# Cross-attention with a token branch on one core: the third transposed piece of x ahead of the first products, and the context's transposes grouped by row count

## The diff under test

`turn_x` for piece 2 is called in step 1, right behind piece 1 and ahead of the products of piece 0; step 2 turns nothing, and all later steps turn their piece as before. In `turn_ctx` the three transposes of 128 rows come first, then the three of 22 rows, then (as before) those of the 4 token rows.

```diff
+TURNED_AT = {0: (), 1: (1, 2), 2: (), GX: ()}
...
                 for c in range(CT):
                     turned(ps_s[:, 2, c * KEYS:c * KEYS + P], ctx_in[:, 0, c * P:(c + 1) * P])
+                for c in range(CT):
                     turned(ps_s[:, 2, c * KEYS + P:(c + 1) * KEYS], ctx_in[0:REM, 1, c * P:(c + 1) * P])
...
                 for m in range(GX + 1):
-                    if 0 < m < GX:
-                        i, kt = divmod(m, KT)
+                    for n in TURNED_AT.get(m, (m,)):
+                        i, kt = divmod(n, KT)
                         if kt == 0:
                             pe.wait_ge(xc_in[i % 2], 16 * (b * XC_LOADS + i // 2 + 1))
-                        if m == 1:
+                        if n == 1:
                             pe.wait_ge(vals_ready, VT_HALF * b + 2)
-                        piece_free(("x", m))
-                        turn_x(i % 2, kt, piece_bank[("x", m)], gx_turned)
+                        piece_free(("x", n))
+                        turn_x(i % 2, kt, piece_bank[("x", n)], gx_turned)
```

## The computation

```python
enc, ca = ctx[:, :150, :], ctx[:, 150:, :]
hs = mha(x @ Wq, enc @ Wk, enc @ Wv)                 # x attends to 150 keys
ca_q1 = einsum('btc,th->bch', ca, Wq_ca)[:, linspace_rows, :]
ca_hs1 = mha(ca_q1, x, x)                            # token queries attend to x
ca_hs2 = mha(ca_hs1 @ Wq, ca @ Wk_ca, ca @ Wv_ca)
out = (hs + ca_hs2) @ Wout + b_out + x
```

## The kernel as it stood

| | before |
|---|---|
| time, median of 3 runs | 1514.12 us (1513.77 to 1514.87) |
| the profiled execution's own time | 1514.71 us |
| its span in the profile | 1512.7 us |
| granted TensorE clock | 1.00 |
| TensorE busy | 1485.7 us, 98% |
| weight loads (PEld) busy | 1237.9 us, 82% |
| VectorE busy | 787.8 us, 52% |
| ScalarE busy | 665.7 us, 44% |
| chain that ended last | PE 93%, DVE 3%, ACT 1%, issue 1%, DMA 1% |

### Profiler output for the unedited kernel

How to read it: one execution, slowest core, us unless ns; L and a number is a source line. 1 busy time by engine, 2 the same in 40 slices (tenths; PEclk the granted TensorE clock), 3 DMA queues, 4 the chain that set the end, 5 groups by cost and what they waited for, 6 DMA issues and landing times.

```text
span 1512.7 us, 24716 instructions
## 1 busy us (share of the span) xinstructions
PE 1485.7 (98%) x10310; PEld 1237.9 (82%) x10310; DVE 787.8 (52%) x1596; ACT 665.7 (44%) x1391; POOL 2.8 (0%) x12
## 2 busy tenths in 40 slices
PE   7999999999999999999999999999999999999998
PEld 5764799999985489999997449999998745999998
DVE  6785535344478363443448815435345873453533
ACT  2558623233266852333335783324234577332322
POOL 0000000000000000000000000000000000000000
PEclk9999999999999999999999999999999999999999
DMA  6640011120252001140035100213005500121101
GB/s 240 229 158 1 7 58 67 61 107 27 105 195 96 1 21 52 58 159 19 28 136 195 57 1 20 96 49 133 10 36 171 172 36 2 35 88 51 62 18 44
DMA packets 46681, 117.28 MB, mean 78 GB/s; under 512 B 3661, under 2 KB 5317, under 8 KB 45019
## 3 DMA queue, kind: packets, MB, share of 16 engines
q1 hardware_dynamic: 37036, 93.91, 17.9%
q10 hardware_dynamic: 9535, 21.80, 3.8%
HBM read 77.33 MB, written 39.17 MB: 77 GB/s over the span
## 4 chain that ended last, share of the span: by engine, by line
PE 93%; DVE 3%; ACT 1%; issue 1%; DMA 1%; SPq 0%
PE ps_w L524 47%; PE ps_s L524 18%; PE ps_t L524 16%; PE ps_t L534 7%; PE ps_w L534 4%; DVE unit_max L1370 2%; ACT work L1170 1%; PE ps_s L534 1%; DMA xc<-in_L_xattn_Wv_ca_dram 0%; DMA xc<-in_x_dram 0%; DVE ca_mat L1386 0%; DVE ot L1483 0%; ACT ot L1153 0%; DVE z_norm L1440 0%; DVE work L1494 0%
## 5 line engine op out<-in xcount | busy, mean ns | idle before, releaser
L524 PE MATMUL ps_w<-wo_h,ot 128*128 128x320 f32 x1280 | 310.4, 314 | 0.6 <-DVE ot L1483 0.6
L1140 ACT ACTIVATE work<-ps_s,neg_max 128x150 f32<-128x150 f32 x512 | 152.1, 402 | 223.4 <-DVE neg_max L1429 223.4
L524 PEld LDWEIGHTS ps_w<-wo_h,ot 128*128 128x128 f32 x1280 | 220.3, 188 | 0.9 <-DVE ot L1483 0.9
L1370 DVE TENSOR_REDUCE unit_max<-ps_s 128x1 f32<-128x512 f32 x304 | 193.2, 683 | 31.7 <-PE ps_s L524 28.4
L524 PE MATMUL ps_w<-wo_l,ot 128*128 128x320 f32 x640 | 197.6, 309 | 0.0
L524 PEld LDWEIGHTS ps_w<-v_all,work 120*128 120x128 f32 x1280 | 170.3, 191 | 3.1 <-issue 2.6
L524 PE MATMUL ps_w<-v_all,work 120*128 120x162 f32 (+1 forms) x1280 | 171.3, 288 | 0.0
L1425 DVE TENSOR_REDUCE neg_max<-ps_s 128x6 f32<-128x900 f32 x64 | 70.0, 1094 | 165.3 <-PE ps_s L524 165.3
L524 PE MATMUL ps_s<-keys_h,qt_h 128*128 128x300 f32 (+1 forms) x448 | 140.1, 313 | 0.0
L524 PE MATMUL ps_s<-keys_h,qt_l 128*128 128x300 f32 (+1 forms) x448 | 131.5, 294 | 0.0
L524 PE MATMUL ps_s<-keys_l,qt_h 128*128 128x300 f32 (+1 forms) x448 | 131.2, 293 | 0.0
(11 more groups left out here) (175 smaller groups left out, 2436.6 us busy)
## 6 DMA issues: line engine op xcount, KB each, us to landing
xc<-in_x_dram SPq DMA_DIRECT2D x32, 1280.0 KB, 6.5
out_dram<-work ACTq DMA_DIRECT2D x64, 320.0 KB, 2.2
xt_all<-work SPq DMA_DIRECT2D x60, 256.0 KB, 2.5
xt_l<-xt_all SPq DMA_DIRECT2D x12, 1280.0 KB, 5.6
y_all<-in_L_xattn_Wk_dram SPq DMA_DIRECT2D x4, 960.0 KB
y_all<-in_L_xattn_Wv_dram SPq DMA_DIRECT2D x4, 960.0 KB
pick<-pick_all SPq DMA_DIRECT2D x16, 194.0 KB
xc<-in_L_xattn_Wq_dram SPq DMA_DIRECT2D x1, 1600.0 KB, 10.6
```

Source lines behind the costliest of these rows:

```text
L524: return nc.tensor.matmul(out, lhs, rhs, start=start, stop=stop, skip_group_check=True)
L1140: return nc.scalar.activation(probs[:, h * KEYS:(h + 1) * KEYS], ps_s[:, bank, c * KEYS:(c + 1) * KEYS], exp, bias=neg_max[:, s % 2, h:h + ...
L1370: v.tensor_reduce(unit_max[:, a, n, q:q + 1], bank, AX_X, ALU.max).then_inc(max_free, 1)
```

## Measured

New time over old: 0.9978, so close to no change.

| | before | after |
|---|---|---|
| time, median of 12 runs | 1513.98 us (1513.65 to 1514.87) | 1510.80 us (1510.31 to 1511.27) |
| the profiled execution's own time | 1514.71 us | 1511.17 us |
| its span | 1512.7 us | 1509.2 us |
| granted TensorE clock | 1.00 | 1.00 |

The ratio is 0.9978, with a 95% interval from 0.9970 to 0.9985: 3.2 us less, and the two profiled spans are 3.5 us apart.

The account below looks back on a forecast made before the run. TensorE, busy for 98% of the span, was taken as the bound; 1.8 us for the turn ahead and 1.3 us for the next context's transposes, setup nothing, were summed to 3.2 us: 1510.9 us, range 1509.8 to 1512.9 us.

Parts of the forecast that it names:

- The hole: Ahead of each context's first products: TensorE waits for the last values copy, 1.5 us in four places; four transposes fit.
- The size of the turn ahead: Third piece's four transposes moved ahead of the first products: all 0.46 us leaves the path, in four contexts 1.8 us.
- The order's size: Six transposes of the next context, at three contexts' ends: 0.7 us instead of 1.14, 0.44 us less each, 1.3 us.
- The setup: The setup's transposes: counted as nothing, because loads and their waits follow there.
- The rival that the prediction named, with 1512.7 us,: Alternation not the cost, products 0.1 us later: only 4 x 0.36 = 1.4 us off; chance of within 0.2%: 0.47.

## Afterwards

### Why the prediction was right

The time came out 3.2 us shorter (1513.98 to 1510.80 us, ratio 0.9978) where 3.2 us was forecast. The main cause is the order of the transposes in the context, and next to it the filled hole: with the order alone the kernel took 1512.00 us against 1514.27 us, with the turn ahead alone 1512.78 us against 1514.27 us. That the forecast sum came out to 0.1 us is partly luck: by the traces one term was about 0.3 us too large, one 0.2 us too small, and one of 0.4 us was left out.

- **The hole.** The prediction said that TensorE stood idle ahead of the first products, waiting for ScalarE's last copy of the values, and that a turn (the four transposes of one piece of x) put there costs nothing. This held: four extra transposes there, with nothing moved, left the time at 1514.33 us against 1514.27 us, and the products started 0.98 us after the second piece's turn with and without them.
- **The size of the turn ahead: too large.** It was given as 0.46 us in each of four contexts, 1.8 us, the time from the third piece's first transpose to the next products. What left the path is 0.39 us, 1.56 us in four: from the products' start to the fourth piece's turn it was 2.21 us before and 1.82 us after. A stretch's length where it stood (0.46 us) was taken for what its removal gives; the products on either side, 0.90 and 0.85 us when they ran apart, take 1.82 us when they run together, 0.07 us more.
- **The order's size: too small.** Five changes between 128 and 22 rows were priced so that six transposes would go from 1.14 to 0.70 us. They went to 0.63 us, 0.51 us less at each of three places, 1.5 us. The three long ones with the one change took 0.42 us where 0.43 was estimated; it is the three short ones that took 0.21 us and not 0.27. The projection behind them did not wait, as forecast: VectorE ended at 396.51 us and it started at 396.67 us.
- **The setup: the step that was wrong.** The prediction counted its transposes as nothing, "because loads and their waits follow there". But the load of x is itself issued only after the keys and the product with Wout, which stand behind these transposes on TensorE. From the transposes' start to that load's issue it is 11.94 us in every kernel that alternates and 11.51 us with the grouped order: 0.43 us, and the first turn of x waits for that load (it started at 43.05 us before and at 42.62 us after). With only the setup's order changed the time was 1513.76 us against 1514.27 us, ratio 0.9996 (0.9988 to 1.0005), which alone would not prove it.
- **The rival that the prediction named, with 1512.7 us,** was that alternation is not what makes the transposes dear, and that the products start 0.1 us later behind the inserted turn. Both are refuted: the products started 0.98 us after the second piece's turn before and after the change. With the short rows first, equally grouped but with one change more from many rows to few and back, the kernel took 1511.85 us, and the stretch from the last long matmul ahead of the context's transposes to the next projection 1.27 us, against 1.03 us with the long rows first and 1.54 us alternating. The stretch has two such changes there and back, against one and three, so each costs 0.24 to 0.27 us. The weight loads show where: a load of 22 or 4 rows behind a matmul of 98 or 128 rows starts only after a pause, of 0.20, 0.12 and 0.12 us at the three changes of the kernel before and of 0.17 to 0.19 us in the grouped ones, while 4 rows behind 22 follow without one. On the way back a load of 128 rows starts 0.16 us after the load of 22 rows ahead of it, where 22 behind 22 take 0.06 us. Between 98 and 128 rows there is no such pause, so it is not every change of the row count that costs. The Trainium skill, page "TensorEngine Tiling (Array Packing)", section "Key Properties", says that changing the tiling mode, unlike changing the tile, makes TensorE drain; by its list of modes (section "Available Configurations") 22 and 4 rows fit one mode of 32 rows, and 98 or 128 rows take another. The trace agrees: there is no pause from 22 to 4 rows and none between 98 and 128, and there is one at each change from many rows to few. That these transposes change the mode is shown by nothing else here.

The three terms by the traces, 1.56 + 1.53 + 0.43 us, make 3.5 us, the difference of the two profiled spans (1512.7 and 1509.2 us). The medians give 3.2 us, with an interval of 2.3 to 4.5 us (0.9985 and 0.9970 of 1514 us), so both fit. Taken one at a time the two parts gave 1.5 and 2.3 us by the medians, 3.8 us together, with intervals that hold the traces' 1.56 and 1.96 us.

### What to carry to other kernels

On an engine that is busy for 98% of the span, look at each remaining wait for an engine that is late by itself, and move into it work that is ready, then recount between two fixed points on either side: with the turn ahead that gave 0.39 us a context, not the 0.46 us that the moved work had taken. Where matmuls or transposes of few rows stand between full ones, put them side by side and keep the number of changes small: each change from 98 or 128 rows to 22 or 4 and back cost 0.24 to 0.27 us. That shortens a kernel only where the work behind can start earlier, as the projection could here. Ahead of a wait for a DMA, ask what its issue waits for before counting work there as hidden.

### What was not expected of the hardware

A transpose of 128 x 128 in float32 took 0.109 us from start to start when nothing was waited for, but the first products behind a wait cost some more: the sixteen products took 1.82 us behind a hole of 0.11 us, and 1.75 us when the transposes ran right up to them. By the starts of the single matmuls the 0.07 us lie in one step: the second product starts 0.125 us after the first behind the hole, and 0.051 us after it where the transposes ran up to them. The weight loads themselves, from the first product's to the next transpose's, take 1.74 us behind the hole and 1.75 us without it, so it is the distance from a load to its matmul that differs. What sets that distance was not tried.

The pause at a change of rows also has a floor. In the whole kernel before, a weight load of 64 rows or fewer behind one of 128 rows never starts sooner than 0.20 us after the start of the last matmul ahead of it, while loads of 97, 98 or 120 rows behind loads of 128 can start 0.002 us after it. So the printed pause, which counts from the end of the load before, says less than the distance from the last matmul's start.
